# Cross-attention and ternary FFN for 16 batches: the batch loop written out, deeper load rings, LayerNorm moved to other engines

### Which function is being tuned?

```python
def _layernorm(x, axis=-1, eps=1e-05): ...
# attention, per batch, with input_seq = _layernorm(x)
q = input_seq @ Wq.T + bq; k = ctx @ Wk.T + bk; v = ctx @ Wv.T + bv
x = x + softmax(q @ k.T) @ v
# FFN on _layernorm(x): a second LayerNorm with gamma and beta, 8-bit steps, ternary weights
xn = layernorm(_layernorm(x)) * gamma + beta
scale = max(abs(xn)) / 127          # one maximum over all batches
xq = round(clip(xn / scale, -127, 127)) * scale
wq = alpha * sign(w) * (abs(w) > 0.7 * mean(abs(w)))
x = x + xq @ wq.T
```

### What was edited?

The loops are written out for all 16 batches. ctx_t_sb, ctx_sb and the split context get 5, 4 and 3 buffers instead of 2; the context load of 125 rows becomes one of 112 and one of 13; x and the output are laid out row by row, so that each row of a load or store is contiguous, and the weights come in smaller loads in another order. Queries are projected for 2, 2, 4, 4 and 4 batches at once. The normalising of x (xn) goes from VectorE to POOL but for batch 0, z from VectorE to ScalarE below batch 13, with a shift made on POOL; x + bv is added for 2 or 4 batches at once. y and its maximum are taken per pair. The scores of batches 0 and 1 are plain f32. The rounding offset is removed by matmuls of a constant tile with the weights, four for each pair of batches, instead of one with their column sums, and POOL no longer rounds. The core of the diff:

```diff
-            load_x(0)
-            sp.dma_start(wqk_sb[:, :], wqk).then_inc(wqk_in, 16)
-            load_x(1)
-            load_ctx_t(0, 0)
-            load_ctx_t(1, 1)
-            sp.dma_start(wvf_sb[:, :], wvf).then_inc(wvf_in, 16)
-            load_ctx(0, 0)
-            load_x(2)
...
+    GROUPS = [(0, 2), (2, 4), (4, 8), (8, 12), (12, 16)]
+    RT, RC, RH = 5, 4, 3
+    X_PARTS = [(0, 2), (2, 4), (4, 8), (8, 12), (12, 16)]
+    UNITS = [(0, 2), (2, 4), (4, 6), (6, 8), (8, 10), (10, 12), (12, 14), (14, 15), (15, 16)]
+    Z_ON_DVE = 13
+    PIECES = [(b, b + 2) for b in range(0, B, 2)]
+    ROUND_BY = {"dve": (0, 1, 2, 3, 4), "act": (5, 6, 7)}
+    FINISH_BY = {"dve": (0, 1, 2, 4, 5, 7), "pool": (3, 6)}
...
+                sp.dma_start(x_sb[:, lo:hi, :].rearrange("p b d -> p (b d)"), xr[:, lo * D:hi * D]).then_inc(x_in[n], 16)
...
+            def load_ctx(b):
+                at_least(sp, o_in_psum, b - RC + 1)
+                sp.dma_start(ctx_sb[0:TP16, b % RC, :], ctx_rows[b][0:TP16, :]).then_inc(ctx_in[b % RC], 16)
+                sp.dma_start(ctx_sb[TP16:TP, b % RC, :], ctx_rows[b][TP16:TP, :]).then_inc(ctx_in[b % RC], 16)
...
+            load_x(0)
+            load_wqk(0)
+            load_wqk(1)
+            load_ctx_t(0)
+            load_x(1)
+            load_ctx_t(1)
+            load_ctx_t(2)
+            load_ctx(0)
+            load_x(2)
+            sp.dma_start(wv_sb[:, :], wv).then_inc(wv_in, 16)
...
+            def layer_norm_x(p):
+                pair = slice(2 * p, 2 * p + 2)
+                pool.wait_ge(mv1_ready, 2 * p + 2)
+                nc.gpsimd.tensor_scalar(ve1[:, pair], mv1[:, pair, 1], EPS, None, ALU.add).then_inc(ve1_ready, 1)
+                pool.wait_ge(ve1_ready, p + 1)
+                nc.gpsimd.tensor_tensor(rstd1[:, pair], ve1[:, pair], minus_half[:, :], ALU.pow).then_inc(rstd1_ready, 1)
+            def normalise_x(b):
+                pool.wait_ge(rstd1_ready, b // 2 + 1)
+                at_least(pool, xn_t_in_psum, b // 2 - 1)
+                nc.gpsimd.tensor_scalar(xn[:, b % 4, :], x_sb[:, b, :], mv1[:, b, 0:1], rstd1[:, b:b + 1],
+                                        ALU.subtract, ALU.mult).then_inc(xn_ready, 1)
...
+            def project(g, m):
...
+                for i, (w, xt) in enumerate(((qk_hi, xn_t_hi), (qk_hi, xn_t_lo), (qk_lo, xn_t_hi))):
...
+                    for k in range(KD):
+                        last = nc.tensor.matmul(q_bank(g, m)[:, 0:n], w[:, k, m * P:(m + 1) * P], xt[:, g % 2, k, 0:n],
+                                                start=(i == 0 and k == 0), stop=(i == 2 and k == KD - 1))
+                last.then_inc(q_in_psum, 1)
...
+                if not split(b):
+                    pe.wait_ge(ctx_t_in[b % RT], 16 * (b // RT + 1))
+                    for k in range(KD):
+                        pe.wait_ge(q_hi_ready, k + 1)
+                        last = nc.tensor.matmul(to[0:SQ, 0:SK], q_f[:, k, cols], ctx_t_sb[:, b % RT, k * SK:(k + 1) * SK],
+                                                start=(k == 0), stop=(k == KD - 1))
...
+            def take_off_offset(n):
+                lo, hi = PIECES[n]
+                for k in range(KD):
+                    for b in range(hi - lo):
+                        nc.tensor.matmul(ps_tail[n][0:SQ, b * D:(b + 1) * D], minus_offset[:, :], w_q[:, k, :],
+                                         start=(k == 0 and b == 0), stop=False, skip_group_check=True)
...
+            for t in range(3, B):
+                scores(t + 1)
+                if t in PROJECT_AT:
+                    project(*PROJECT_AT[t])
+                transpose_probs(t)
+                attend(t - 1)
+                if t in XN_AT:
+                    transpose_xn(XN_AT[t])
+                transpose_z(t - 2)
+                context_of(t)
...
+            def normalise(b):
+                if not 0 <= b < Z_ON_DVE:
+                    return
+                act.wait_ge(shift2_ready, b + 1)
+                at_least(act, z_in_psum, b - 1)
+                nc.scalar.activation(z[:, b % 2, :], x1_sb[:, b, :], ACT.Identity, bias=shift2[:, b:b + 1],
+                                     scale=rstd2[:, b:b + 1]).then_inc(z_ready, 1)
+            def affine(u):
+                lo, hi = UNITS[u]
+                act.wait_ge(z_in_psum, hi)
+                n = (hi - lo) * SQ
+                for k in range(KD if hi < B else 1):
+                    last = nc.scalar.activation(y_t[:, k, lo * SQ:hi * SQ], ps_z[:, k * n:(k + 1) * n], ACT.Identity,
...
```

More of the change, by code:

```diff
@@ L29, in cross_attention_then_ternary_ffn, with group, split, splits @@
     TP = SK // KT
-    assert SK == KT * TP and TP <= P and D == KD * P and SQ <= P
+    assert SK == KT * TP and TP <= P and D == KD * P and SQ <= P and B == 16
     ROWS = B * SQ
     W2 = KD * D
-    PAIRS = B // 2
+    SKE = SK + SK % 2
+    TP16 = TP - TP % 16
     ctx_rows = ctx.rearrange("b (p j) d -> b p (j d)", j=KT)
+    GROUPS = [(0, 2), (2, 4), (4, 8), (8, 12), (12, 16)]
+    SLOT = 4 * SQ
+    RT, RC, RH = 5, 4, 3
[5 more added lines that the diff above has]
+    FINISH_BY = {"dve": (0, 1, 2, 4, 5, 7), "pool": (3, 6)}
+    EARLY = 5
+    def group(b):
+        return next(g for g, (lo, hi) in enumerate(GROUPS) if lo <= b < hi)
+    def split(b):
+        return group(b) > 0
+    def splits(b):
+        return max(0, b - 1)
+    def x_part(b):
+        return next(n for n, (lo, hi) in enumerate(X_PARTS) if lo <= b < hi)
     with ExitStack() as stack:
@@ L176, in at_least, with q_bank, q_cols @@
         def at_least(eng, semaphore, n):
[L178 to L190, removed]
+            if n > 0:
+                eng.wait_ge(semaphore, n)
         def after_piece(semaphores, by, n):
-            name = next(e for e, pairs in by.items() if n in pairs)
+            name = next(e for e, pieces in by.items() if n in pieces)
             return semaphores[name], by[name].index(n) + 1
[L197 to L223, removed]
-            return y_t[:, k, bass.ds(b * SQ, SQ)]
+        def q_bank(g, m):
+            return (ps_q, {0: ps_o, 1: ps_att, 2: ps_xn}.get(g, ps_q))[m]
+        def q_cols(b):
+            lo = GROUPS[group(b)][0]
+            return slice((b - lo) * SQ, (b - lo + 1) * SQ)
         block = stack.enter_context(nc.Block())
@@ L254, in _ @@
             sp.dma_start(bv_all[:, :], bv.partition_broadcast(SQ)).then_inc(bv_in, 16)
-            load_ctx(1, 1)
-            load_ctx_t(3, 1)
+            load_ctx_t(3)
+            load_ctx(1)
+            load_ctx_t(4)
             load_x(3)
-            load_ctx_t(4, 0)
-            with sp.Fori(1, (B - CTX_T_AHEAD) // 2) as pair:
-                for par in range(2):
-                    load_ctx(2 * pair + par, par)
-                    load_ctx_t(2 * pair + par + CTX_T_AHEAD, (par + CTX_T_AHEAD) % 2)
@@ L263, in _ @@
-            for b in range(2 * ((B - CTX_T_AHEAD) // 2), B):
-                load_ctx(b, b % 2)
-                if b + CTX_T_AHEAD < B:
-                    load_ctx_t(b + CTX_T_AHEAD, (b + CTX_T_AHEAD) % 2)
-            for n in STORE_ORDER:
+            sp.dma_start(wf_sb[:, :], wf).then_inc(wf_in, 16)
+            load_ctx(2)
+            load_ctx_t(5)
+            load_ctx(3)
+            load_x(4)
+            for b in range(4, B):
+                if b + 2 < B:
+                    load_ctx_t(b + 2)
+                load_ctx(b)
@@ new lines, in layer_norm_x1 @@
+            def layer_norm_x1(b):
+                if not 0 <= b < B:
+                    return
+                one = slice(b, b + 1)
+                pool.wait_ge(mv2_ready, b + 1)
+                nc.gpsimd.tensor_scalar(ve2[:, one], mv2[:, b, 1:2], EPS * EPS / (1.0 + EPS), None, ALU.add).then_inc(ve2_ready, 1)
+                pool.wait_ge(ve2_ready, b + 1)
+                nc.gpsimd.tensor_tensor(rstd2[:, one], ve2[:, one], minus_half[:, 0:1], ALU.pow).then_inc(rstd2_ready, 1)
+                if b < Z_ON_DVE:
+                    pool.wait_ge(rstd2_ready, b + 1)
+                    nc.gpsimd.tensor_scalar(shift2[:, one], mv2[:, b, 0:1], rstd2[:, one], -1.0, ALU.mult, ALU.mult).then_inc(shift2_ready, 1)
@@ new lines, in _ @@
+            pool.wait_ge(half_ready, 1)
+            layer_norm_x(0)
+            normalise_x(1)
+            layer_norm_x(1)
+            normalise_x(2)
+            normalise_x(3)
+            low_ctx_t(2)
+            add_bv(0)
+            layer_norm_x(2)
+            normalise_x(4)
+            normalise_x(5)
+            low_ctx_t(3)
+            add_bv(1)
+            layer_norm_x(3)
+            normalise_x(6)
+            normalise_x(7)
+            LN_AT = {2: 4, 3: 5, 5: 6, 6: 7}
+            ADD_AT = {2: 2, 4: 3, 7: 4}
@@ L341, in _ @@
+            for t in range(1, B + 1):
+                if t in LN_AT:
+                    layer_norm_x(LN_AT[t])
+                    normalise_x(2 * LN_AT[t])
+                    normalise_x(2 * LN_AT[t] + 1)
+                low_ctx_t(t + 3)
```

(265 more changed lines are left out.)

790 lines of the change are left out of this document (272 added, 518 removed).

### What did one profiled run look like?

One profiled execution on the slowest core, in us unless ns is written; L12 is line 12 of the kernel. 1 busy time (PEld: TensorE's weight loads), 2 busy tenths in 40 slices (PEclk: granted clock), 3 DMA queues, 4 the chain that ended last, 5 costly groups with the idle time before them and its releaser, 6 DMA issues.

```text
span 114.2 us, 2489 instructions
## 1 busy us (share of the span) xinstructions
PE 98.7 (86%) x713; PEld 90.0 (79%) x713; DVE 89.5 (78%) x237; ACT 62.2 (54%) x160; POOL 67.9 (59%) x116
## 2 busy tenths in 40 slices
PE   6886879619999999998998998998999999999940
PEld 6766579418999899897997997987989998878520
DVE  0447983618989999999999999999788878669830
ACT  4034675443418185783965868483885575427320
POOL 3222840825698594788688877959869543207440
PEclk9999999985599999999999999999999999999999
DMA  4999699554425354434535354464522230000785
GB/s 104 273 315 297 159 224 269 155 177 157 143 105 159 107 195 148 153 89 186 170 136 171 138 172 135 137 200 143 164 111 85 85 120 0 0 6 0 229 251 162
DMA packets 8600, 17.23 MB, mean 151 GB/s; under 512 B 592, under 2 KB 4288, under 8 KB 8592
## 3 DMA queue, kind: packets, MB, share of 16 engines
q1 hardware_dynamic: 8592, 17.13, 49.4%
HBM read 15.29 MB, written 1.84 MB: 150 GB/s over the span
## 4 chain that ended last, share of the span: by engine, by line
DVE 27%; PE 27%; issue 15%; DMA 15%; POOL 6%; ACT 3%; DVEq 2%; POOLq 1%; SPq 1%; ACTq 0%
PE ps_o_t L426 9%; DMA ctx_t_sb<-ctx_t 8%; DMA x_sb<-x 7%; PE ps_scores L366 4%; DVE z L650 4%; PE ps_att L399 4%; DVE q_t_lo L641 3%; DVE x_sb L761 3%; DVE stats L725 3%; DVE xn L657 2%; DVE stats L666 2%; DVE neg_max L687 2%; PE ps_scores L433 2%; PE ps_probs_t L354 2%; POOL rstd L322 2%
## 5 line engine op out<-in xcount | busy, mean ns | idle before, releaser
L296 POOL TENSOR_TENSOR ctx_t_lo<-ctx_t_sb,ctx_t_hi 128x750 fp32r<-128x750 f32 x15 | 24.8, 1650 | 5.4 <-ACT ctx_t_hi L526 5.4
L426 PE MATMUL ps_o_t<-probs_t,ctx_sb 125*128 125x112 f32 x192 | 25.5, 285 | 0.3 <-issue 0.3
L426 PEld LDWEIGHTS ps_o_t<-probs_t,ctx_sb 125*128 125x128 f32 x192 | 23.9, 200 | 0.7 <-issue 0.7
L526 ACT CAST ctx_t_hi<-ctx_t_sb 128x750 fp32r<-128x750 f32 x16 | 13.2, 826 | 7.5 <-DMA ctx_t_sb<-ctx_t 7.5
L650 DVE TENSOR_SCALAR z<-x_sb,mv,rstd 112x256 f32<-112x256 f32 (+1 forms) x16 | 15.2, 949 | 1.1 <-issue 1.0
L546 ACT ACTIVATE probs<-ps_scores,neg_max 112x375 f32<-112x375 f32 x16 | 9.2, 574 | 12.4 <-DVE neg_max L687 12.4
L553 ACT ACTIVATE y_t<-ps_z_t,wvf_sb,gamma_n 128x112 f32 (+1 forms) x31 | 12.3, 454 | 3.5 <-PE ps_z_t L417 2.7
L313 POOL TENSOR_TENSOR xbv<-x_sb,bv_all 112x256 f32<-112x256 f32 x16 | 13.3, 834 | 0.0
L657 DVE TENSOR_SCALAR xn<-x_sb,mv,rstd 112x256 f32<-112x256 f32 (+1 forms) x16 | 11.9, 743 | 1.3 <-POOL rstd L309 1.2
L307 POOL TENSOR_TENSOR ve<-mv,eps 112x1 f32<-112x1 f32 x16 | 3.6, 227 | 15.4 <-DVE mv L670 15.4
L539 ACT ACTIVATE q_t_hi<-ps_q_t,qk_b 128x224 fp32r<-128x224 f32 x15 | 5.9, 443 | 9.3 <-PE ps_q_t L386 9.3
(11 more groups left out here) (142 smaller groups left out, 234.8 us busy)
## 6 DMA issues: line engine op xcount, KB each, us to landing
ctx_t_sb<-ctx_t SPq DMA_DIRECT2D x16, 375.0 KB, 4.8
ctx_sb<-ctx SPq DMA_DIRECT2D x16, 375.0 KB
out<-out_sb SPq DMA_DIRECT2D x7, 224.0 KB, 2.6
x_sb<-x SPq DMA_DIRECT2D x2, 448.0 KB, 10.3
x_sb<-x SPq DMA_DIRECT2D x1, 672.0 KB, 10.9
wvf_sb<-wvf SPq DMA_DIRECT2D x1, 514.0 KB, 11.1
wqk_sb<-wqk SPq DMA_DIRECT2D x1, 513.0 KB, 4.2
x_sb<-x SPq DMA_DIRECT2D x1, 224.0 KB, 2.7
```

The costliest lines, as they stand in the source:

```text
L296: nc.gpsimd.tensor_tensor(ctx_t_lo[:, par, :, 0:SK], ctx_t_sb[:, par, :].rearrange("p (k t) -> p k t", k=KD), ctx_t_hi[:, par, :, 0:SK].bi ...
L426: last = nc.tensor.matmul(ps_o_t[:, m * SQ:(m + 1) * SQ], ctx_sb[:, par, j, m * P:(m + 1) * P], probs_t[:, par, j, :], start=(j == 0), sto ...
L526: nc.scalar.copy(ctx_t_hi[:, other, :, 0:SK], ctx_t_sb[:, other, :].rearrange("p (k t) -> p k t", k=KD))\
```

### How fast was the old version?

| | |
|---|---|
| median of 3 runs | 115.92 us (115.39 to 115.97) |
| span of the profiled execution | 114.2 us |
| TensorE matmul busy | 98.7 us (86%) |
| VectorE busy | 89.5 us (78%) |
| ScalarE busy | 62.2 us (54%) |
| POOL busy | 67.9 us (59%) |
| HBM read / written | 15.29 MB / 1.84 MB, 150 GB/s over the span |

### What was expected?

Loads bound the start, VectorE and nearly TensorE the middle, then a tail of 17.9 us. From 115.92 us, 6.5 at the start and 4 in the middle come off: about 105.4; predicted 105.0 us, range 100.5 to 110.5.

### Faster or slower?

Slower: a run takes 17.4% more time than it did.

The changed kernel takes 135.89 us, median of 4 runs (135.26 to 137.49), against 115.94 us before: a ratio of 1.174, interval 1.164 to 1.184. It is 20 us slower, where 10.9 us less were forecast. Medians and ranges here are over all runs, ratios leave out the runs in a slower state that some executions fall into. The profiled execution has a span of 133.8 us (114.2 before).

A forecast was written before the change was run, and what follows sets the result against it.

The forecast's parts named there:

- VectorE stops being the limit: Middle, batches 1 to 15: VectorE, full before at 4.97 and 4.83 of 5 us, no longer limits; TensorE is next, about 5% away.
- POOL has room for it: Work moved off VectorE fits on POOL, busy 3.8 to 4.4 of 5 us, and on ScalarE, 2.8 to 3.8.
- taken off VectorE: Whole kernel: 13 of 16 z at 0.949 us and 15 of 16 xn at 0.743 us leave VectorE, 23.5 us.
- The strongest way to the other side: Every batch waits for POOL's late low part of the context: 0.4 us over 14 batches, 121.5 us; chance of slower 0.05.
- The gain at the start: Before batch 1's product: deeper rings and new load order bring it to about 21 us, 6 to 7 us gained in all.
- The middle: Batch 1's to batch 15's product: some 3 us gained until TensorE limits, about 1 us more from wider projections.
- The tail: After batch 15's product, 17.9 us from 96.32 us to the end: taken as unchanged, added offset matmuls fitting TensorE's idle time.

### Why was the prediction wrong?

**Main cause.** The kernel became 20 us slower because the normalising of x was put on POOL, whose in-order queue then had more work between batches 1 and 9 than that stretch had taken before (48.01 us against 40.52 us), and because ScalarE was made to wait for that queue ahead of work that the queue itself needed. With xn alone back on VectorE the kernel took 122.68 us instead of 135.89, 13.2 us less; with one swap on ScalarE besides, the high part of the context ahead of z, it took 117.2 us, and no difference to the kernel before (116.75 us in the runs beside it) was left (ratio 1.002, interval 0.995 to 1.010). These two edits undo the whole loss; loads, rings, wide projections and the written-out loops were kept in that run. How much of the 13.2 us is the length of POOL's queue, and how much TensorE's own wait for a late xn (7.7 us in the changed kernel, 3.8 of them in this stretch), is not settled: with x + bv moved to VectorE instead, 6.1 us of POOL's work in the stretch that feeds only the residual, 3.3 us came back.

**"VectorE stops being the limit" was right, and brought nothing as the change stood.** VectorE's work between batches 1 and 9 fell from 38.77 to 28.29 us. The stretch still became 18.7 us longer. The half of the move that took z to ScalarE does pay in the right order: with xn on VectorE the kernel took 123.7 us with z on VectorE, 122.68 us with z on ScalarE ahead of the high part of the context, and 117.2 us with it behind.

**"POOL has room for it" is the step that failed.** The prediction read POOL's room from two windows of before, 3.8 to 4.4 us busy in 5 us, so 0.6 to 1.2 us free, and gave xn no price on POOL. From batch 1 to 9 POOL had been free for 9.8 us (40.52 less 30.69), and 17.3 us of work came. Three things were mis-sized.

- The price. One xn took 1.24 us on POOL; the prediction knew only 0.743 us, the mean on VectorE. The median there was 0.41 us: the mean held xn of up to 2.31 us. The 23.5 us "taken off VectorE" thus overstated the work that moved: VectorE's busy time fell by 19.7 us (89.5 to 69.8), while the 15 xn put on POOL were 18.4 us of work there. The Trainium skill, GPSIMD Engine Reference, section 4.1 Engine selection, sends elementwise work to VectorE and says of GpSimd (POOL) that with one input it is "roughly line-rate". The trace agrees with the first; the second does not hold for this instruction, at 1.24 us against 0.41 us.
- The bunching. xn is not spread over 16 batches: the projections for four batches at once want it early, and POOL makes its last xn by 71.3 us, before the product of batch 7. Averages over the kernel hide this: POOL's busy share of the span is 59% before and after.
- The loop. Waits came on top of the work. In the stretch from batch 1 to 9 POOL was busy 48.01 us and the stretch took 59.20 us; with xn on VectorE it was 33.83 and 47.35 us, with x + bv on VectorE instead 41.89 and 54.60 us. In these three kernels the stretch is POOL's work plus 11 to 13.5 us, whether xn or x + bv is taken away; with z back on VectorE it is not (15.8 us more than POOL's work, 18.0 with xn back as well), so this is no rule for every order. With only ScalarE's order swapped, POOL's work stayed (48.62 us), its wait for the high part (4.3 us) went, and the kernel took 129.69 us.

**The danger was named, with a sixth of its size per batch.** The strongest way to the other side was that POOL falls behind with the low part of the context and every batch waits, at 0.4 us per batch, 121.5 us in all, and 5% was the chance of slower. The mechanism is in the main what happened; the term was 18.7 us over 8 batches, 2.3 us per batch. It should have come from a count of POOL's work per stage rather than from its free share in two windows.

**A rival that fell: z and its shift.** ScalarE stood 20.8 us waiting for POOL's shift, the largest wait of the trace. With z on VectorE and no shift at all the kernel took 137.54 us in its one run: VectorE then waited for the inverse root from the same queue. The largest wait named the queue that was late, not the instruction to move.

**The gain at the start came only in part.** 6 to 7 us were expected by batch 1's product. It started at 26.97 us (before 27.42). Part of what was missing is the late xn of batches 2 to 5, for which TensorE waited 3.1 and 0.8 us there: with xn on VectorE the product started at 25.04 us, 2.4 us earlier than before and still not 6. The rest stays open.

**The middle gave what was forecast only at its end.** A gain of 3 to 4 us was forecast for it. With both edits the stretch from batch 9 to 15 took 24.45 us instead of 26.82, a gain of 2.4 us; batches 1 to 9 took 44.91 us instead of 40.52, though POOL's work was only 34.20 us. With all normalising, xn and z, back on VectorE the kernel took 123.7 us, 8 us more than the kernel before in the runs beside it, though ScalarE then waits for no shift: the parts of the change that stay gave their whole forecast gain in no kernel tried. What holds that stretch was not tried apart; the trace with both edits shows waits of TensorE for xn (7.5 us in the whole span) and xn on VectorE of up to 2.44 us beside a median of 0.41 us.

**The tail grew.** It was taken as unchanged. From the product of batch 15 to the end it took 21.18 us, 1.7 us more than before (19.44). TensorE now waits 1.18 us for z of batch 14 ahead of the Wv product of batch 15; that this makes the 1.7 us was read from the trace and not tried.

**The lower clock came with the waits.** The mean granted clock from batch 1 to 9 was 0.86 (0.95 before), and with the two edits 0.97; it fell between 46 and 47 us, when TensorE had been busy 2.96 us from 40 to 45 us and 0.42 us in the next two, and again behind 70 us, after 3.18 us of work from 65 to 70 us. It lengthened products: the same 12 matmuls took 1.50 us for batch 2 and, at a clock of 0.50, 2.90 us for batch 3. Its own share of the 18.7 us was not tried apart.

### What carries over to other kernels?

Before work goes to an engine that looks half idle, count the engine's work stage by stage with the price that the operation has on that engine, and compare it with the length of the stage, not of the kernel. Then follow each new hand-over around: if an in-order engine waits for a queue ahead of an instruction that this queue needs, the two run in turn, and the order of two instructions was worth some 6 us here. Read the median and the longest beside the mean: a mean that a few long ones raise overstates what moving the work will free.

### What did the runs show of the hardware?

POOL and VectorE held each other up in these traces. With z on VectorE, a z (0.38 us at 40.01 us, as POOL went from one instruction, until 40.10 us, to the next, from 40.20 us) lasted 2.42 us from 45.34 us on, while a POOL addition of 2.34 us ran from 45.28 us: z ended 0.14 us behind it. With x + bv on VectorE, POOL's ve (0.23 us in the mean of the changed kernel) took 1.09 us from 43.99 us on and ended 0.10 us behind an addition on VectorE. The Trainium skill, SBUF — State Buffer, section "SBUF: two separate sides", says that POOL shares a pair of ports with VectorE instructions in a two-port mode or with two inputs in SBUF, as an exclusive lock that whichever starts first holds for its whole instruction. Both pairs of numbers agree with that; whether z runs in a two-port mode no run here shows.

A per-element instruction with two scalars per row was three times as long on POOL as on VectorE (1.226 against 0.410 us, medians of 15 xn of 112x256).
